# The second router's columns ride on the value and output projections

**Trace summary.** One profiled execution on the slowest core, in us unless ns is written; L12 is line 12 of the kernel. 1 busy time (PEld: TensorE's weight loads), 2 busy tenths in 40 slices (PEclk: granted clock), 3 DMA queues, 4 the chain that ended last, 5 costly groups with the idle time before them and its releaser, 6 DMA issues.

```text
span 2152.1 us, 44641 instructions
## 1 busy us (share of the span) xinstructions
PE 1707.4 (79%) x11000; PEld 903.1 (42%) x11000; DVE 1727.2 (80%) x3266; ACT 1591.4 (74%) x3081; POOL 1009.1 (47%) x1965
## 2 busy tenths in 40 slices
PE   5688888776777878887787788888878888798895
PEld 5677777664222222222222222222222222466663
DVE  4346555547899999999999999999999999666540
ACT  1244444345799999999999999999999999433321
POOL 1233333332145555555555555655655555463442
PEclk7799999988899999999999999999999999777755
DMA  3666666573111111111111111111111110145543
GB/s 89 182 173 199 193 192 199 165 223 117 55 30 33 29 28 30 32 28 29 32 29 29 32 30 28 30 32 29 29 32 30 28 30 26 38 128 150 150 115 107
DMA packets 216436, 170.05 MB, mean 79 GB/s; under 512 B 33547, under 2 KB 197491, under 8 KB 216371
## 3 DMA queue, kind: packets, MB, share of 16 engines
q1 hardware_dynamic: 205459, 141.69, 22.9%
q0 software_dynamic: 7168, 12.24, 2.0%
q10 hardware_dynamic: 3744, 15.34, 1.9%
HBM read 117.95 MB, written 51.19 MB: 79 GB/s over the span
## 4 chain that ended last, share of the span: by engine, by line
DVE 45%; PE 23%; issue 22%; DMA 3%; ACT 2%; POOL 2%; SPq 2%; DVEq 1%; POOLq 0%; ACTq 0%
DVE stat L1890 32%; DVE stat L1896 8%; PE ps L1178 4%; PE ps L893 2%; PE ps L954 2%; PE ps L854 2%; PE ps L965 2%; PE ps L847 2%; PE ps L1167 1%; PE ps L1179 1%; PE ps L987 1%; DMA arena<-in_L_ffn_w 1%; PE ps L1144 1%; DVE x L1735 1%; DVE bn L1721 1%
## 5 line engine op out<-in xcount | busy, mean ns | idle before, releaser
L1890 DVE TENSOR_REDUCE stat<-ps 128x1 f32<-128x746 f32 x768 | 711.3, 926 | 7.2 <-PE ps L1017 7.1
L1030 PE MATMUL ps<-parts 99*128 99x373 bf16 x1476 | 370.3, 332 | 135.3 <-ACT x_t L1335 58.9
L1017 PE MATMUL ps<-parts 96*128 96x373 bf16 x1476 | 369.2, 332 | 111.4 <-ACT x L1326 56.1
L1050 PE MATMUL ps<-x_t,v_head 128*17 128x373 f32 (+1 forms) x1536 | 313.0, 486 | 0.0
L1335 ACT ACTIVATE x_t<-ps 128x746 f32<-128x746 f32 x384 | 307.3, 800 | 5.9 <-PE ps L1030 5.1
L1017 PEld LDWEIGHTS ps<-parts 96*128 96x128 bf16 x1476 | 102.0, 109 | 428.7 <-ACT xin L1326 113.3
L1030 PEld LDWEIGHTS ps<-parts 99*128 99x128 bf16 x1476 | 102.3, 108 | 366.6 <-ACT x_t L1335 156.8
L1614 POOL CAST mp<-stat 128x6 bf16<-128x6 f32 x128 | 24.2, 189 | 452.6 <-DVE stat L1890 452.6
L1641 POOL TENSOR_TENSOR stat<-stat,plus_half 128x6 f32<-128x6 f32 x128 | 170.9, 1335 | 14.7 <-POOL mp L1624 6.9
L1326 ACT ACTIVATE x<-ps,stat 128x746 f32<-128x746 f32 x192 | 171.3, 892 | 8.3 <-DVE stat L1890 7.1
L1896 DVE TENSOR_REDUCE stat<-xin 128x1 f32<-128x746 f32 x192 | 176.9, 922 | 0.0
(11 more groups left out here) (287 smaller groups left out, 3456.8 us busy)
## 6 DMA issues: line engine op xcount, KB each, us to landing
arena<-in_L_ffn_w SPq DMA_DIRECT2D x176, 256.0 KB, 3.6
parts<-parts_dram SPq DMA_DIRECT2D x246, 72.0 KB
parts_dram<-parts ACTq DMA_DIRECT2D x26, 576.0 KB, 4.2
parts<-parts_dram SPq DMA_DIRECT2D x246, 48.0 KB
ys_dram<-v_all SPq DMA_DIRECT2D x40, 256.0 KB, 2.2
max_dram<-mp_t SPq DMA_DIRECT2D x512, 1.1 KB
v_all<-xs_dram SPq DMA_DIRECT2D x8, 832.0 KB, 6.3
parts<-parts_dram SPq DMA_DIRECT2D x246, 24.0 KB
```

Source lines behind the costliest of these rows:

```text
L1017: last = nc.tensor.matmul(ps[0:m, 2 * (t % 2) + r, 0:W], q_of(g, slot)[0:SK, c0:c0 + m], k_of(g, slot)[0:SK, r * PITCH:r * PITCH + W], sta ...
L1030: last = nc.tensor.matmul(ps[0:m, 4 + r, 0:W], k_of(g, slot)[0:STACK, c0:c0 + m], q_of(g, slot)[0:STACK, r * PITCH:r * PITCH + W], start=T ...
L1050: last = nc.tensor.matmul(ps[c:c + VD, bank, 0:W], v_head[slot // 2][0:m, k, :], e_ring[n_slot(slot, k)][0:m, r, 0:W], start=(kt == 0), st ...
L1890: nc.vector.tensor_reduce(stat[slot][:, 0, t:t + 1], ps[:, 2 * (t % 2):2 * (t % 2) + 2, 0:W], XY_AXES, ALU.max, negate=True).then_inc(s["n ...
```

**Timings so far.**

- time, median of 3 runs: 2158.97 us (2152.97 to 2162.84)
- the profiled execution: 2153.91 us
- its span in the profile: 2152.1 us
- PE busy: 1707.4 us, 79%
- DVE busy: 1727.2 us, 80%
- ACT busy: 1591.4 us, 74%
- POOL busy: 1009.1 us, 47%
- chain that ended last: DVE 45%, PE 23%, issue 22%

**Computes.**

```python
h = relu(conv1d(x, 5 taps))                          # (8, 746, 128)
h = h + linear_attention(norm(h))
h = h + top1_of_6_experts(norm(norm(h)))             # 128 -> 512 -> 128
# two softmax attentions over the same rows, mixed by a small gate network
n = norm(h)
attn1, attn2 = softmax(q1 k1' / 4), softmax(q2 k2' / 4)    # 8 heads of 16
h = h + ((alpha * attn1 + (1 - alpha) * attn2) @ (n Wv)) @ Wo
# the second router and its 16 experts
x4 = norm(h)
probs = softmax(x4 @ switch_w.T + switch_b)          # switch_w (16, 128)
e, p = argmax(probs), max(probs)
kept = position of the row within its expert < 447
h = h + p * where(kept, x4 @ expert_w[e].T + expert_b[e], x4)
```

**Modification.** The row sums that the router needs are split: with z = h @ switch_w.T, the router's logits are (z - mean(h) * sum(switch_w)) * rstd + switch_b. And z is built from parts that other products can carry: the 16 router columns stand behind the 128 columns of Wv (for the rows of the third norm) and, as Wo @ switch_w.T, behind those of Wo. The new tensor z_all keeps the first share for every sample. The x4 transposes, their copy and the route products are taken out. x4 itself is made by ScalarE from a scale and a shift, the shift by GpSimd. The bias products of a group become one product ahead of the group's four. Some buffers are put in the place of others to make room, and v_all holds the head's columns in another order.

```diff
+CE = C + E1
...
+    "zs": (0, 0, 12, 0, 0),
...
-    DVE: {1: [("qk3", B - 2)], 7: [("mix", B - 1), ("x3s", B - 1)], 8: [("x3n", B - 1)], 12: [("qk0", B - 1)],
-          13: [("qk1", B - 1)], 14: [("qk2", B - 1)], 15: [("qk3", B - 1)]},
+    DVE: {1: [("qk3", B - 2)], 4: [("zs", B - 2)], 7: [("mix", B - 1), ("x3s", B - 1)], 8: [("x3n", B - 1)], 12: [("qk0", B - 1)],
+          13: [("qk1", B - 1)], 14: [("qk2", B - 1)], 15: [("qk3", B - 1)], 18: [("zs", B - 1)]},
...
-    "x4n": (0, 0, 16.5, 0, 0),
 }
 ROUTE = {
-    "x4t": (0.5, 2, 0, 0, 0),
-    "route": (3, 5.5, 5, 0, 0),
+    "route": (0, 5.5, 5, 0, 0),
+    "x4n": (0, 2, 0, 0, 0),
...
+                    nc.tensor.transpose(ps[:, 2, 0:P], w_o[:, 0:C], ident[:, :])
+                    nc.tensor.matmul(ps[:, 3, 0:E1], x_mean[:, :], sw_t[:, :], start=True, stop=True).then_inc(s["nat_ps"], 1)
+                    pe.wait_ge(s["nat_sb"], N_NAT + 2)
+                    nc.tensor.matmul(ps[:, 4, 0:E1], gram_v[:, :], sw_t[:, :], start=True, stop=True).then_inc(s["nat_ps"], 1)
...
-                    per_tile(3, [cols(x3_t)], [w_v[:, :]]).then_inc(s["v_ps"], 1)
+                    for t in range(NT):
+
+                        last = nc.tensor.matmul(ps[:, 6 + t // WT, 0:WT * CE].rearrange("p (h w d) -> p h w d", w=WT, d=HD)[:, :, t % WT, :],
+                                                cols(x3_t)(t), w_v[:, :].rearrange("p (h d) -> p h d", d=HD), start=True, stop=True)
+                    last.then_inc(s["v_ps"], 1)
...
-                    per_tile(1, [cols(fo_t)], [w_o[:, :]]).then_inc(s["wo_ps"], 1)
-                elif item == "x4t":
-                    pe.wait_ge(s["x4_sb"], b + 1)
+                    for t in range(NT):
+                        last = nc.tensor.matmul(ps[:, 2 + t // WT, (t % WT) * CE:(t % WT + 1) * CE], cols(fo_t)(t), w_o[:, :],
+                                                start=True, stop=True)
+                    last.then_inc(s["wo_ps"], 1)
+                elif item == "pick":
+
+                    pe.wait_ge(s["onehot"], b + 1)
                     need(pe, s["rank_read"], b)
-                    turn(2, x4[b % 2]).then_inc(s["x4t_ps"], 1)
-                elif item == "route":
-                    pe.wait_ge(s["x4t_sb"], b + 1)
-                    for t in range(NT):
-                        last = nc.tensor.matmul(ps[:, 4, t * E1:(t + 1) * E1], cols(x4_t)(t), sw_t[:, :],
-                                                start=(t == 0), stop=(t == NT - 1), skip_group_check=True)
-                    last.then_inc(s["route1_ps"], 1)
...
-                    for j in group1(g):
-                        o = ps[:, 7, (j % 4) * P:(j % 4 + 1) * P]
-                        nc.tensor.matmul(o, xs1_t[(NG1 * b + g) % 2][:, (j % 4) * P:(j % 4 + 1) * P], wb[:, j, 0:C], start=True, stop=False)
-                        nc.tensor.matmul(o, ones_bf[0:PARTS, :], wb[0:PARTS, j, C:BW].bitcast(BF16),
-                                         start=False, stop=True).then_inc(s["up1_ps"], 1)
+                    js = group1(g)
+                    nc.tensor.matmul(ps[:, 7, 0:len(js) * C].rearrange("p (n c) -> p n c", c=C), ones_bf[0:PARTS, :],
+                                     wb[0:PARTS, js[0]:js[-1] + 1, C:BW].bitcast(BF16), start=True, stop=False, skip_group_check=True)
+                    for j in js:
+                        nc.tensor.matmul(ps[:, 7, (j % 4) * P:(j % 4 + 1) * P], xs1_t[(NG1 * b + g) % 2][:, (j % 4) * P:(j % 4 + 1) * P],
+                                         wb[:, j, 0:C], start=False, stop=True, skip_group_check=True).then_inc(s["up1_ps"], 1)
...
+                    nc.scalar.activation(v_all[:, bass.ds(b, 1), :, 0:HD].rearrange("p a (r k) d -> p (a r) k d", r=R),
+                                         pair(3).rearrange("p r (k d) -> p r k d", d=HD), ACT.Copy)
+                    last = b == B - 1 if isinstance(b, int) else False
+                    z = nc.scalar.activation(z_now[:, :, :].rearrange("p (r w) e -> p r (w e)", r=R), ps[:, 6:8, PITCH:WT * CE], ACT.Copy)
+                    z.then_inc(s["v_sb"], 1)
+                    if last:
+
+                        act.wait_ge(s["v_sb"], B)
+                        nc.scalar.activation(ps[:, 6:8, PITCH:512], ones_row[:, 0:1].unsqueeze(1).to_broadcast((P, R, 512 - PITCH)),
+                                             ACT.Copy).then_inc(s["v_sb"], 1)
...
+                elif item == "x4n":
+
+                    need(act, s["scattered1"], 16 * NT * (b - 1))
+                    act.wait_ge(rstd_ready["x4"], b + 1)
+                    for t in range(NT):
+                        last = nc.scalar.activation(x4[b % 2][:, t, :], h_all[:, b, t * C:(t + 1) * C], ACT.Identity, bias=shift[:, t:t + 1],
+                                                    scale=rstd["x4"][:, t:t + 1])
...
+                    pool.wait_ge(s["rstd_xf"], b + 1 if k == "xf" else B + b + 1)
                     nc.gpsimd.tensor_tensor(shift[:, :], rstd[k][:, :], neg_mean[:, :], ALU.mult).then_inc(rstd_ready[k], 1)
...
+                pool.wait_ge(s["x4_sb"], b + 1)
...
+                elif item == "zs":
+
+                    dve.wait_ge(s["v_sb"], b + 1)
+                    c.mark(nc.vector.tensor_tensor(deviation[:, :], var_eps["x3"][:, :], rstd["x3"][:, :], ALU.mult))
+                    c.link(nc.vector.tensor_tensor(z_mean[:, :, :], bc(mv["x3"][:, :, 0], E1), sw_sum[:, :].unsqueeze(1).to_broadcast((P, NT, E1)), ALU.mult))
+                    c.link(nc.vector.tensor_tensor(z_now[:, :, :], z_now[:, :, :], bc(deviation[:, :], E1), ALU.mult))
+                    settle(dve, s["dve_passed"])
+                    c.link(nc.vector.tensor_tensor(z_all[:, bass.ds(b, 1), :, :].rearrange("p a t e -> p (a t) e"), z_now[:, :, :], z_mean[:, :, :], ALU.add))
...
-                    nc.vector.tensor_tensor(as_pair(kept(b)), as_pair(kept(b)), pair(1), ALU.add).then_inc(s["h3_sb"], 1)
+                    got = ps[:, 2:4, 0:WT * CE].rearrange("p r (w c) -> p r w c", c=CE)
+                    h3 = kept(b).rearrange("p (r w) c -> p r w c", r=R)
+                    c.mark(nc.vector.tensor_tensor(h3, h3, got[:, :, :, 0:C], ALU.add))
+                    nc.vector.tensor_tensor(z_now[:, :, :].rearrange("p (r w) e -> p r w e", r=R), z_all[:, b, :, :].rearrange("p (r w) e -> p r w e", r=R),
+                                            got[:, :, :, C:CE], ALU.add).then_inc(s["h3_sb"], 1)
+                    c.sync()
+                    norm_stats(c, "x4", kept(b))
+                elif item == "route":
+                    dve.wait_ge(rstd_ready["x4"], b + 1)
                     dve.wait_ge(s["h3_sb"], b + 1)
-                    norm_stats(c, "x4", kept(b))
-                elif item == "x4n":
-                    need(dve, s["scattered1"], 16 * NT * (b - 1))
-                    need(dve, s["x4t_ps"], b - 1)
-                    normalise("x4", b, kept(b), x4[b % 2], "x4_sb")
-                elif item == "route":
-                    dve.wait_ge(s["route1_ps"], b + 1)
-                    c.link(nc.vector.tensor_tensor(r_c[:, :, :], ps[:, 4, 0:NT * E1].rearrange("p (t e) -> p t e", e=E1),
-                                                   sw_b[:, :].unsqueeze(1).to_broadcast((P, NT, E1)), ALU.add))
+                    c.link(nc.vector.tensor_tensor(z_mean[:, :, :], bc(mv["x4"][:, :, 0], E1), sw_sum[:, :].unsqueeze(1).to_broadcast((P, NT, E1)), ALU.mult))
...
+                    dve.wait_ge(s["x4_sb"], b + 1)
```

More of the change, by code:

```diff
@@ L381, in build @@
         w_qk = sb("w_qk", [P, 4, C])
-        w_v = sb("w_v", [P, C])
-        w_o = sb("w_o", [P, C])
+        w_v = sb("w_v", [P, CE])
+        w_o = sb("w_o", [P, CE])
+        sw_sum = sb("sw_sum", [P, E1])
+        z_now = sb("z_now", [P, NT, E1])
+        deviation = sb("deviation", [P, NT])
+        z_all = sb("z_all", [P, B, NT, E1])
         g1 = sb("g1", [H * 8, H * GH1])
@@ L391, in build @@
         sw_b = sb("sw_b", [P, E1])
-        ex_b = sb("ex_b", [E1, C])
-        ex_rest = sb("ex_rest", [E1, C])
-        ex_parts = sb("ex_parts", [E1, PARTS, C], BF16)
+        inv_all = sb("inv_all", [P, STEPS, NT])
+        ex_home = inv_all[0:E1, :, :].rearrange("p j t -> p (j t)")
+        ex_b, ex_rest = ex_home[:, 0:C], ex_home[:, C:2 * C]
+        ex_parts = ex_home[:, 2 * C:2 * C + PARTS * C // 2].bitcast(BF16).rearrange("p (a c) -> p a c", a=PARTS)
         def conv_w(i):
@@ L484, in build @@
                      "stats_step", "feat_ready", "feat_ps", "feat_sb", "g1_ps", "g1_sb", "g2_ps",
[2 rows of a table removed]
+                     "g2_sb", "g3_ps", "g3_sb", "fused", "fused_ps", "fused_sb", "wo_ps", "h3_sb", "x4_sb", "logit1_sb", "exp1_sb", "onehot", "rank_ps", "rank_read", "pos1_sb", "eid1_sb",
                      "ex_step", "ex_split", "xs1_zeroed", "wb_ready", "wv_ready", "wb_stored", "scattered1", "turn1_ps", "turn1_sb", "up1_ps", "out1_sb",
@@ L514, in build @@
             (w_qk[:, 2, :], L1_attn_Wq2), (w_qk[:, 3, :], L1_attn_Wk2),
```

(79 more changed lines are left out.)

**Effect.** The kernel now needs 1.6% less time.

The changed kernel takes 2116.99 us, the median of four runs (2114.15 to 2125.10), against 2155.97 us for the kernel before in the same comparison: a ratio of 0.9838, 95% interval 0.9803 to 0.9872, so 39 us less. The profiled execution took 2114.15 us, its span is 2112.3 us.

The account below looks back on a forecast made before the run. The prediction took TensorE to set the end in the last part, from about 1850 us. Gains of 46 us, less 10 for GpSimd's order and 6 ahead of that part, made 30 us less: 2129 us, between 2110 and 2149 in 8 of 10.

Parts of the forecast that it names:

- TensorE sets the end of the last part: Last part, from about 1850 us: TensorE, busy 45.97 of 50 us between 1950 and 2000, carries the chain of waits.
- The bias products are worth 0.35 us a group, 14 us in all: Experts' products, last part: one wide bias product saves loads and gaps, 0.35 us per full group of four, 1.7 a sample.
- Transposes, copy and route product are worth 4 us a sample, 32 us in all: Head of each of eight samples, last part: removing these 5.1 us saves 4, as TensorE then waits for the one-hot.
- GpSimd's gathers and scatters take back 10 us: Last part: GpSimd's gathers, scatters and norm steps delay the next sample's rows, losing 1.3 us a sample, 10 in all.
- The work ahead of the last part costs 6 us: Ahead of the last part: added eviction and VectorE work costs 3 us, plus 3 for two samples among the row maxima.
- The slower end: the front loses 2 us a sample, and the last part only turns saved time into waits, 2172 us: Front without slack, last part waiting for loaded rows and longer at low clock: 2172 us; chance of slower 0.04.

**Why the time came out as it did, and where the prediction was wrong.**

**The main cause.** The kernel went from 2155.97 to 2116.99 us, 39 us less, and most of it comes from the bias products: with one wide bias product ahead of each group's four expert products as the only edit, the kernel took 2122.80 us against 2156.26, 33.5 us less. Not because one product replaced four: with four narrow products ahead of each group in its place, the changed kernel took 2118.08 us. It is that no 3-row product stands between 128-row products any more. The old kernel, its bias products narrow and interleaved as they were but over 128 rows instead of 3 (the added rows are zero), took 2123.38 us against 2157.66. With 3 rows, the next expert product's weights began to load 0.15 us after the bias product's start, and with 128 rows at its start; a pair of expert and bias product takes 0.57 us at full clock, and 0.33 us with 128 rows. So the two changes of the number of rows around one small product cost 0.24 us at full clock. The Trainium skill, on its page TensorEngine Tiling (Array Packing), section Key Properties, says that changing the tiling mode drains TensorE; under Available Configurations it lists modes of 128, 64 and 32 rows to a tile. If a plain product of 3 rows counts as one in a mode of 32 rows, which no run here tests by itself, the trace agrees with that rule.

**The clock was part of it.** In the kernel before, the experts of the last three samples ran at a granted clock of 0.50 (1.2 GHz) throughout, although TensorE was busy for 28.88 of 30 us between 2040 and 2070. With the 3-row products ahead of the group, or over 128 rows, the clock from 2040 to 2100 us is 0.66 to 0.77, with TensorE busy for 13 to 21 of each 30 us. A group of four took 3.63 us interleaved at half clock, takes 2.40 us ahead at half clock, and 1.30 us at full clock. It isn't so that 3-row products always hold the clock down: in the kernel before, the first five samples' groups ran at full clock with them in between (2.2 to 2.3 us each). Why it stays down at the end is not shown; that it rises there when they go is shown by four kernels (the changed one, the wide product alone, four narrow ones ahead, and 128 rows).

**The total came out in the forecast's range, from terms that did not all hold.** The forecast was 30 us less, 2129 us, by 46 us gained, 10 lost to GpSimd's order and 6 lost ahead of the last part. Step by step:

- *TensorE sets the end of the last part.* Right for the kernel before. It was busy there for 262.1 of 317 us; after the change for 169.1 of 282 us, and the end is set elsewhere. TensorE's work fell by 93 us and the part by 35.
- *The bias products are worth 0.35 us a group, 14 us in all.* This step failed. Its ground was that the wide product moves the same columns and saves only loads and gaps. A group at full clock went from 2.30 to 1.40 us, 0.9 us less, and in the last samples from 3.63 to between 1.30 and 2.40 us. Measured alone, the term is 33.5 us. The forecast looked at the bias product's own duration, 0.23 us; it left out that the expert product's weights beside it had to wait, and that the clock would rise.
- *Transposes, copy and route product are worth 4 us a sample, 32 us in all.* Less the forecast's own 10 and 6 us of losses, 16 us should be left. With the bias products interleaved as before, this part of the change (the router's columns riding on the value and output projections, x4 made by ScalarE) gives 14.9 us; with the wide product already there it takes the time from 2122.80 to 2116.99 us, about 6 us.
- *GpSimd's gathers and scatters take back 10 us.* The mechanism is right and the amount too small for how much the rest had shrunk. TensorE's wait for the experts' rows went from 1.6 to 50.2 us in total, and a stage takes 25 to 29 us, where the forecast reckoned with 25 before its deduction. In one such stage of the changed kernel six gathers, six scatters and two norm steps keep GpSimd from 1996.86 to 2015.14 us. With one gather in place of six the kernel took 2087.30 us, and the wait fell to 29.6 us; how the rest divides between the scatters and the transfers' way stays open. The two parts of the change gave 48.4 us separately and 39.0 us together, so 9.4 us less than their sum.
- *The work ahead of the last part costs 6 us.* No such cost is seen. VectorE has 4.9 us more work in the 180 us from 170 on, TensorE 1 us more, and the first row maximum starts at 502.9 us against 504.4. With the riding columns alone the row minima end at 1836.4 us, without them at 1835.0 (the kernel before) and 1834.7 (the wide product alone): within the scatter of these kernels.
- *The slower end: the front loses 2 us a sample, and the last part only turns saved time into waits, 2172 us.* One half came true: the waits grew by 48.6 us, and with the wide product there the riding columns are worth only about 6 us. The front lost nothing that shows. Its price doesn't add up either: 2158.97 and eight times 2 us are 2175.

So the bias products' term was too small by about 20 us, and the riding columns' 16 us, their losses already off, too large by about 10 once the wide product was there. The two errors have opposite signs and partly cancel, and it is partly luck that the time lies in the range.

**What to carry to other kernels.**

Keep products of few rows out of a stream of full ones: put them together ahead of it, or, where the zero rows are in memory anyway, let them read all 128. Either took 34 us off this kernel, and the second is a change of two indices. Cost a small product by the distance from start to start of its neighbours and not by its own duration. And when two savings on one engine are each worth something, look for what takes over before adding them: here TensorE came to wait for a queue of gathers and scatters at 1.3 us each, on an engine that was busy for less than half of the span, and a fifth of the sum was lost.

**What was not expected of the hardware.**

- A bfloat16 product over 3 rows between float32 products over 128 cost more than the same product over 128 rows: 0.57 against 0.33 us a pair at full clock, 34 us in this kernel.
- The granted clock didn't follow TensorE's busy share in the profile: 0.50 at 28.88 of 30 us busy with the 3-row products in between, 0.70 at 13.41 of 30 us busy in the changed kernel, same stretch (2040 to 2070 us).
- In float32 with half the columns, the 3-row product between made a pair 1.34 us instead of 0.94 at half clock and 0.78 instead of 0.57 at full clock, and the kernel 96 us slower.
